# Two of four base tiles with the first x tile, the other two caught up with the second, a fourth x tile taken tile by tile, and a last group in halves

## The chip, the cores and the metric
The kernel runs on all 8 cores of one Trainium2 chip, each on its own 2048 of the 16384 rows of x, with no exchange between cores. The time is the device time in microseconds of the slowest core. Each core has TensorE (matmuls into 8 PSUM banks of 128 x 512 f32), VectorE (DVE), ScalarE (ACT), GpSimd (POOL), the sync engine (SP), which here only issues transfers, and 16 DMA engines.

## The reference
```python
xn = layernorm(x)                                  # x: 2 x 8192 x 4096, eps 1e-5, no affine
w_masked = weight * elem_mask                      # 32x32 blocks whose mask sum is > 0
s = einsum('bsk,nk->bsn', xn, w_masked)            # 4096 x 4096
y = einsum('bth,oh->bto', xn, W_base) + b_base     # 4096 x 4096
z = einsum('bth,erh->bter', xn, lora_A[active])    # 4 active experts of rank 8
contribs = einsum('bter,eor->bteo', z, lora_B[active]) * 2.0
logits = (einsum('bth,eh->bte', xn, router_W) + router_b)[..., active]
alpha = softmax(log(domain_prior[active] + 1e-12) + logits)
g = silu(y + einsum('bteo,bte->bto', contribs, alpha))
out = x + s * g
```

## The kernel before
**Tiles.** A core's 2048 rows of x are four x tiles t = 0 to 3 of 512 rows (the moving operand, `xq(t, kc)`). All of x stays in SBUF as bf16 (`xn`). The 4096 output features are 32 tiles of 128 (i = 0 to 31), for the masked weights (s tiles) and for the base weights (y tiles, here also base tiles). One group, s or y of (i, t), is 32 matmuls of 512 columns over the 32 chunks kc of K, into one PSUM bank. So the fixed work is 32 x 4 x 2 x 32 matmuls. The normalization is not applied to x: the products are of raw x, and VectorE corrects each bank with the mean (`mbc`), the reciprocal deviation (`rbc`) and the sum of the weight tile (`wbs`, `wms`), in `y_evac` (L852 on) and `s_evac` (L870 on).

**Startup.** The first three base tiles (0, 1, 2, in `wbuf`) and base tile 3 (in `wb3`, the space of the staging slots 2 and 3) are multiplied while x arrives. GpSimd issues 82 loads that convert f32 to bf16 on the way: 64 pieces of x (t, j), j = 0 to 15, of two chunks each; 16 quarters of base tiles; gathers of the LoRA weights (`gather_a`, `gather_b(0)`). At most six are in flight: load n waits until load n - 6 has landed (`turn`). The order stands twice, in `cast_positions` and in the GpSimd program. TensorE follows with `y_pair(t, j)` (L400 on): six matmuls, three base tiles by the two chunks of piece (t, j). In the phases t = 1 to 3, `y3_chunks` (L413 on, matmul L420) adds tile 3 with the x tile before.

**Statistics.** The router logits, the LoRA products and the sums of x come from `stat_group(t, g)` (L431), eight chunks each, into the bank `misc`. ScalarE squares every piece of x (`square`, L1099), VectorE adds the squares (`add_squares`, L754, L757, L759), `sq_sum` (L439) sums them over partitions. Then VectorE and TensorE alternate: `fin_stat`, `transposes` (L445), `fin_mean`, `bcast_mean` (L451), `fin_rstd`, `mean_evac` (L826), `fin_alpha`, `bcast_rstd` (L455), `rstd_evac`, `zw_rows` (L460), `fin_zw` (L850), and the LoRA matmuls (`lora`, L466) that close a y bank. All of these steps of a tile t share `misc` and one another's places, and stand in the hand-written order of each engine's program, hooked to the piece j of the next x tile. `tile_sum` (L486) sums a startup weight tile by matmuls of one column; VectorE copies the sum out (`sums_evac`, L704).

**The s tiles.** SP loads f32 weights and int32 masks in quarters of 512 KB into four staging slots (`ring`, whose order is in `ring_positions`). VectorE reduces mask blocks (`mask_red`, L714), TensorE spreads the sums (`mask_sum`, L496), VectorE makes the 0/1 values (`texp_evac`, L724) and multiplies the weights with them into `wbuf` (`wm_mult`, L742). The tiles s(0) to s(3) reuse the buffers of base tiles 0 to 2; `wm_mult` of them waits for `u_done`, which TensorE signals at the end of each x tile's three groups. The s groups (`s_chunks`, L508) and, from tile 4 on, the y groups (`y_group`, L518) then run one after another to the end. After each s group: `s_evac` on VectorE, `add_res` on GpSimd (L1189), `store` on ScalarE's queue. `scale_g` on GpSimd (L1183) multiplies each SiLU result (ScalarE, L1114) with `rbc`. `bank_plan` gives each group one of seven banks, in the order of the groups' starts, and the number of evacuations to wait for.

## Time and profile before
| | us |
|---|---|
| median of 3 runs | 1882.08 (1880.69 to 1884.75) |
| the profiled execution, device time | 1880.43 |
| its span (slowest core, core 5) | 1878.8 |
| spans of the 8 cores | 1870.8 to 1878.8 |
| TensorE busy | 1836.7 (98%) |
| VectorE, POOL, ScalarE busy | 1254.6, 391.6, 279.6 |
| DMA traffic | 284.61 MB, mean 151 GB/s |
| mean granted TensorE clock | 0.995 |

Times in the rows are microseconds from the start of the span of core 5. A row of a timeline has the start, the duration, the engine, the line, the operation with its tiles, and in brackets how long the engine had stood idle and what ended that. A matmul's duration includes its way through the array; the distance of two matmuls' starts is what one costs. L-numbers are lines of the kernel before.

### The profile page before, as it was taken

The numbers are of one execution on the slowest core, as the hardware profiler recorded it, in microseconds if no ns is written. First come the engines' busy times: TensorE is split into PE (matmuls) and PEld (weight loads), VectorE is DVE, ScalarE is ACT, GpSimd is POOL, SyncE is SP. The second block draws the span as 40 slices with busy tenths as digits, with TensorE's granted clock in tenths as the row PEclk, the third lists the DMA queues.
The fourth block names the chain that finished last, engine by engine and source line by source line (L and its number), as shares of the span: only waits on it lengthen the run. The fifth ranks groups of instructions, "written<-read, shape, count | busy, mean of one in ns | idle before, by whom it ended". The sixth has DMA issues, their size and how long they took to land.

```text
span 1878.8 us, 27438 instructions; the slowest of 8 cores (1870.8 to 1878.8 us)
## 1 busy us (share of the span) xinstructions
PE 1836.7 (98%) x8956; PEld 827.2 (44%) x8956; DVE 1254.6 (67%) x2029; ACT 279.6 (15%) x321; POOL 391.6 (21%) x345
## 2 busy tenths in 40 slices
...
GB/s 144 148 175 89 214 245 175 159 151 133 137 168 157 164 150 127 143 157 169 157 153 138 143 147 162 158 160 149 134 140 168 158 158 150 132 142 161 163 152 34
DMA packets 102956, 284.61 MB, mean 151 GB/s; under 512 B 11808, under 2 KB 11936, under 8 KB 102816
## 3 DMA queue, kind: packets, MB, share of 16 engines
...
## 4 chain that ended last, share of the span: by engine, by line
PE 94%; DMA 4%; DVE 1%; issue 1%; ACT 0%; POOLq 0%; DVEq 0%; ACTq 0%; SPq 0%
PE pb L508 47%; PE pb L518 41%; PE pb L407 2%; DMA xn<-xa 2%; DMA wbuf<-wbp 2%; PE pb L420 1%; PE pb L466 1%; DMA lbp<-bp,gidx 1%; PE pb L431 1%; PE pb L486 0%; DMA stage<-wp 0%; DVE wbuf L742 0%; PE pb L439 0%; DVE mbc L826 0%; PE pb L496 0%
## 5 line engine op out<-in xcount | busy, mean ns | idle before, releaser
L508 PE MATMUL pb<-xn,wbuf 128*128 128x512 bf16 x4096 | 891.3, 379 | 0.0
L518 PE MATMUL pb<-xn,wbuf 128*128 128x512 bf16 x3584 | 781.4, 379 | 0.0
L508 PEld LDWEIGHTS pb<-xn,wbuf 128*128 128x128 bf16 x4096 | 397.9, 98 | 475.4 <-issue 0.4
L518 PEld LDWEIGHTS pb<-xn,wbuf 128*128 128x128 bf16 x3584 | 346.2, 98 | 416.1 <-issue 6.3
L1189 POOL TENSOR_TENSOR xres<-xres,gbuf 128x512 f32<-128x512 f32 x128 | 191.4, 1496 | 739.6 <-DVE gbuf L882 739.6
L664 DVE TENSOR_TENSOR sb<-wbuf 128x512 f32<-128x512 bf16 x224 | 209.5, 935 | 155.7 <-ACT wbuf L1091 114.1
L1183 POOL TENSOR_TENSOR gbuf<-gbuf,rbc 128x512 f32<-128x512 f32 x128 | 152.4, 1192 | 643.0 <-ACT gbuf L1114 643.0
L1114 ACT ACTIVATE gbuf<-gbuf,cf_sb 128x512 f32<-128x512 f32 x128 | 92.1, 722 | 858.9 <-DVE gbuf L868 851.0
L1091 ACT CAST wbuf<-stage 128x1024 bf16<-128x1024 f32 x112 | 116.4, 1042 | 595.3 <-issue 525.3
L742 DVE TENSOR_TENSOR wbuf<-stage,texp 128x1024 bf16<-128x1024 f32 x128 | 159.9, 1254 | 3.0 <-DMA stage<-wp 2.2
L667 DVE TENSOR_TENSOR sb<-sb 128x256 f32<-128x256 f32 x224 | 142.5, 636 | 24.0 <-DVE sb L664 0.9
L714 DVE TENSOR_REDUCE pooled<-stage 128x32 bf16<-128x1024 int32 x128 | 154.4, 1212 | 0.2 <-issue 0.2
L877 DVE SCALAR_TENSOR_TENSOR sb<-mbc,wms,pb 128x512 f32<-128x512 bf16 x128 | 95.3, 745 | 80.4 <-PE pb L508 61.3
L864 DVE SCALAR_TENSOR_TENSOR gbuf<-mbc,wbs,pb 128x512 f32<-128x512 bf16 x128 | 95.6, 747 | 65.4 <-PE pb L518 36.5
L407 PE MATMUL pb<-xn,wbuf 128*128 128x512 bf16 x384 | 101.5, 405 | 31.3 <-DMA xn<-xa 18.9
L882 DVE TENSOR_TENSOR gbuf<-sb,gbuf 128x512 f32<-128x512 f32 x128 | 89.4, 699 | 22.5 <-DVE sb L877 22.5
L868 DVE TENSOR_TENSOR gbuf<-gbuf,rbc 128x512 f32<-128x512 f32 x128 | 88.6, 692 | 13.3
L407 PEld LDWEIGHTS pb<-xn,wbuf 128*128 128x128 bf16 x384 | 36.3, 102 | 83.1 <-issue 51.0
L704 DVE COPY wms<-pb 128x1 f32<-128x1 f32 x32 | 5.0, 158 | 100.1 <-PE pb L480 96.0
L678 DVE TENSOR_TENSOR wred<-wred,sb 128x128 f32<-128x128 f32 x168 | 49.1, 292 | 18.2 <-DVE sb L675 1.1
L675 DVE TENSOR_TENSOR sb<-sb 128x128 f32<-128x128 f32 x168 | 49.1, 292 | 17.5
L1099 ACT ACTIVATE xres<-xn 128x1024 bf16<-128x1024 bf16 x43 | 45.3, 1055 | 47.0 <-DMA xn<-xa 35.4
(111 smaller groups left out, 399.8 us busy)
## 6 DMA issues: line engine op xcount, KB each, us to landing
stage<-mkp SPq DMA_DIRECT2D x128, 512.0 KB, 4.4
stage<-wp SPq DMA_DIRECT2D x128, 512.0 KB, 4.7
stage<-wbp SPq DMA_DIRECT2D x112, 512.0 KB, 3.8
xres<-xa ACTq DMA_DIRECT2D x128, 256.0 KB, 3.1
out<-xres ACTq DMA_DIRECT2D x128, 256.0 KB, 2.2
...
stage<-wbp POOLq DMA_DIRECT2D x4, 256.0 KB, 11.0
```

The source lines that it names most:

```text
L407: mm = eng.matmul(bank("y", i, t)[:], y_tile(i)[:, kc * 128:(kc + 1) * 128], xq(t, kc), start=kc == 0, stop=False)
L508: mm = eng.matmul(bank("s", i, t)[:], w[:, kc * 128:(kc + 1) * 128], xq(t, kc), start=kc == 0, stop=kc == NK - 1)
L518: mm = eng.matmul(bank("y", i, t)[:], w[:, kc * 128:(kc + 1) * 128], xq(t, kc), start=False, stop=kc == NK - 1)
L664: eng.tensor_tensor(sb[:], buf[:, o:o + 512], buf[:, o + 512:o + 1024], ALU.add).then_inc(tree_d, 1)
L667: eng.tensor_tensor(sb[:, 0:256], sb[:, 0:256], sb[:, 256:512], ALU.add).then_inc(tree_d, 1)
L714: eng.tensor_reduce(ov, iv, AX.X, ALU.add).then_inc(ring_us[slot("m", i, q)], 1)
L742: eng.tensor_tensor(o, i1, i2, ALU.mult).then_inc(ring_us[s], 1)
L864: eng.scalar_tensor_tensor(gs(i, t), mbc[:, col(t)], wbs[:, i:i + 1], bank("y", i, t)[:], ALU.mult, ALU.add).then_inc(evac_d, 1)
L877: eng.scalar_tensor_tensor(sb[:], mbc[:, col(t)], wms[:, i:i + 1], bank("s", i, t)[:], ALU.mult, ALU.add).then_inc(evac_d, 1)
L1091: eng.copy(y_tile(i)[:, quarter(q)], ring[s]).then_inc(ring_us[s], 1)
L1183: eng.tensor_tensor(gs(i, t), gs(i, t), rbc[:, col(t)], ALU.mult).then_inc(gr_d, 1)
L1189: eng.tensor_tensor(xres[m % NX][:], xres[m % NX][:], gs(i, t), ALU.add).then_inc(radd_d, 1)
```

## The change
1. **Startup.** Only base tiles 0 and 1 are multiplied with x tile 0. The quarters of tile 2 are loaded behind x(0,11), x(0,15), x(1,1) and x(1,2), those of tile 3 behind x(1,4), x(1,6), x(1,8) and x(1,10) (before: x(1,1), (1,3), (1,5), (1,7)). New, `y2_first` multiplies tile 2 with x tile 0: 16 chunks ahead of x(1,0), 8 each behind x(1,2) and x(1,3). The sum of tile 2 moves behind piece 9 of t = 1, that of tile 3 behind piece 12, right ahead of a wait for its copy. Tile 3 with x tile 0 takes the pieces 5 to 12, four chunks each; parts of tile 3 with x tiles 1 and 2 move forward to the ends of t = 1 and t = 2.
2. **The fourth x tile.** Instead of three tiles piece by piece, tiles 0 and 3 go with the arriving pieces, then tile 1 and tile 2 whole (`y_chunks`). The statistics of x tile 2 stand in this, those of x tile 3 behind tile 1. `u_done` is signalled per base tile, so `wm_mult(0, ..)` waits for tile 0 alone.
3. **VectorE.** `texp_evac(0)` moves from piece 10 to piece 13 of t = 3, evacuations of x tile 2 to the pieces 11 to 13; two of the mask products move ahead of the last squares.
4. **Slots.** The last two weight quarters of s(0) use slots 2 and 3.
5. **The end.** The last s group is two halves of 256 columns (`last_halves`, the second into `misc`), and VectorE does its residual sum too (`last_evac`); two stores of half the size.

```diff
-    order = [0, 1] * 4 + [0] + [2, 3, 1, 0] * (3 * NN)
+    order = [0, 1, 0, 1, 0, 1, 0, 2, 3] + [1, 0, 2, 3] * (3 * NN)
...
-                for i in range(NI):
+                for i in range(2 if t == 0 else NI):
...
+        def last_halves():
+            i, t = NN - 1, NT - 1
+            w = s_tile(i)
+            bank_free(eng, "s", i, t)
+            eng.wait_ge(ws_d, sum_s(i) + 1)
+            for dst, h in ((bank("s", i, t), slice(0, 256)), (misc, slice(256, 512))):
+                for kc in range(NK):
+                    mm = eng.matmul(dst[:, h], w[:, kc * 128:(kc + 1) * 128],
+                                    xq(t, kc)[:, h], start=kc == 0, stop=kc == NK - 1)
+                mm.then_inc(s_cl, 1)
...
+                if t == 1:
+                    if j in (2, 3):
+                        y2_first(8 * j, 8 * j + 8)
+                    if 5 <= j <= 12:
+                        y3_chunks(0, 4 * (j - 5), 4 * (j - 4))
+                elif j < 6:
+                    y3_chunks(t - 1, 20 + 2 * j, 22 + 2 * j)
...
+                if j == 12 and t == 1:
+                    lora(3, 0, False).then_inc(y_cl, 1)
+                    eng.wait_ge(ws_d, 3)
+                    tile_sum(misc[:, 257:258], wb3, 0, NK)
...
                 if j == 12:
                     if t == 1:
                         eng.wait_ge(ws_d, NU)
-                    if t == 3:
-                        eng.wait_ge(texp_d, 1)
                     stat_group(t, 0)
...
+        for j in range(NP):
+            y_chunks(0, 2 * j, 2 * j + 2)
+            y3_chunks(3, 2 * j, 2 * j + 2)
+            if j < 6:
+                y3_chunks(2, 20 + 2 * j, 22 + 2 * j)
...
-                if j == 10 and t == 3:
+                if t == 3 and j == 13:
                     texp_evac(0)
-                if 9 <= j <= 11:
-                    y_evac(j - 9, t - 1)
+                    wm_mult(0, 0)
+                if t == 3 and j == 14:
+                    wm_mult(0, 1)
+                if t < 3 and j in (9, 10, 11, 13):
+                    y_evac(3 if j == 13 else j - 9, t - 1)
+                if t == 3 and 11 <= j <= 13:
+                    y_evac(j - 11, 2)
...
-                eng.wait_ge(u_done, NT)
+                eng.wait_ge(u_done, i + 1)
...
+            for n, (src, h) in enumerate(((bank("s", i, t), slice(0, 256)),
+                                          (misc, slice(256, 512)))):
+                eng.wait_ge(s_cl, m + 1 + n)
+                eng.scalar_tensor_tensor(sb[:, h], mbc[:, col(t)][:, h], wms[:, i:i + 1],
+                                         src[:, h], ALU.mult, ALU.add).then_inc(last_d, 1)
+                eng.wait_ge(last_d, 3 * n + 1)
+                eng.tensor_tensor(gs(i, t)[:, h], sb[:, h], gs(i, t)[:, h], ALU.mult
+                                  ).then_inc(last_d, 1)
+                eng.wait_ge(last_d, 3 * n + 2)
+                eng.tensor_tensor(xres[m % NX][:, h], xres[m % NX][:, h], gs(i, t)[:, h], ALU.add
+                                  ).then_inc(last_d, 1)
```

TensorE from the last two pieces of the first x tile to the second piece of the second, before (`castN_landed` is the landing of a load, numbered modulo six):

```order
L407 MATMUL pb<-xn,wbuf 128x512 [waits cast3_landed]
L407 MATMUL pb<-xn,wbuf 128x512 x5
L407 MATMUL pb<-xn,wbuf 128x512 [waits cast4_landed]
L407 MATMUL pb<-xn,wbuf 128x512 x5
L407 MATMUL pb<-xn,wbuf 128x512 [waits lz_step_done,asum_done,cast5_landed]
L407 MATMUL pb<-xn,wbuf 128x512 x5
L431 MATMUL pb<-xn,lbp 64x512 x8
L407 MATMUL pb<-xn,wbuf 128x512 [waits cast1_landed]
L407 MATMUL pb<-xn,wbuf 128x512 x5
```

and with the change (L409 is `y_pair`, L427 `y2_first`, L447 `stat_group`):

```order
L409 MATMUL pb<-xn,wbuf 128x512 [waits cast1_landed]
L409 MATMUL pb<-xn,wbuf 128x512 x3
L427 MATMUL pb<-xn,wbuf 128x512 [waits lz_step_done,asum_done,wsum_evacuated,cast1_landed]
L427 MATMUL pb<-xn,wbuf 128x512 x7
L427 MATMUL pb<-xn,wbuf 128x512 [waits cast2_landed]
L427 MATMUL pb<-xn,wbuf 128x512 x7
L409 MATMUL pb<-xn,wbuf 128x512 [waits cast3_landed]
L409 MATMUL pb<-xn,wbuf 128x512 x5
L447 MATMUL pb<-xn,lbp 64x512 x8
L409 MATMUL pb<-xn,wbuf 128x512 [waits cast5_landed]
L409 MATMUL pb<-xn,wbuf 128x512 x5
```

The last piece of the first tile has four matmuls instead of six, and two times eight matmuls of tile 2 stand ahead of x(1,0), the second eight behind a load of their own.

TensorE in the fourth x tile, from the mask's matmul to the first statistics group, before:

```order
L496 MATMUL pb<-pooled,cb_sb 128x128 [waits ring1_consumed,ring0_consumed]
L407 MATMUL pb<-xn,wbuf 128x512 [waits cast5_landed]
L407 MATMUL pb<-xn,wbuf 128x512 x5
L420 MATMUL pb<-xn,stage 128x512 x2
L407 MATMUL pb<-xn,wbuf 128x512 [waits cast0_landed]
L407 MATMUL pb<-xn,wbuf 128x512 x5
L420 MATMUL pb<-xn,stage 128x512 x2
L431 MATMUL pb<-xn,lbp 64x512 [waits texp_done,fin_step_done]
L431 MATMUL pb<-xn,lbp 64x512 x7
```

and with the change (L436 is `y3_chunks`, L418 `y_chunks`, L482 `lora`, L512 `mask_sum`; the last L418 are tile 2):

```order
L436 MATMUL pb<-xn,stage 128x512 x2
L418 MATMUL pb<-xn,wbuf 128x512 [waits bank_evacuated]
L418 MATMUL pb<-xn,wbuf 128x512 x3
L482 MATMUL pb<-zwd,lbp 128x512 [waits fin_step_done]
L482 MATMUL pb<-zwd,lbp 128x512 x3
L418 MATMUL pb<-xn,wbuf 128x512 x8
L512 MATMUL pb<-pooled,cb_sb 128x128 [waits ring1_consumed,ring0_consumed]
L418 MATMUL pb<-xn,wbuf 128x512 x20
L447 MATMUL pb<-xn,lbp 64x512 [waits texp_done,fin_step_done]
L447 MATMUL pb<-xn,lbp 64x512 x7
L418 MATMUL pb<-xn,wbuf 128x512 [waits bank_evacuated]
L418 MATMUL pb<-xn,wbuf 128x512 x7
```

The wait for texp stood behind 16 matmuls that follow the mask's matmul, among the arriving pieces; it now stands behind 20, after all pieces and after tile 1, with the LoRA matmuls of x tile 2 just ahead.

VectorE up to texp in the fourth x tile, before, from the first evacuation of x tile 2 (L864, L868):

```order
L864 SCALAR_TENSOR_TENSOR gbuf<-mbc,wbs,pb0 128x512 [waits y_closed,fin_step_done,wsum_evacuated]
L868 TENSOR_TENSOR gbuf<-gbuf,rbc 128x512 [waits bank_evacuated]
L757 TENSOR_TENSOR xres2<-xres2,xres1 128x512 [waits square_done,squares_added]
L759 TENSOR_TENSOR xres2<-xres2,xres1 128x512 [waits half_added]
L724 TENSOR_SCALAR texp<-pb7 128x128 [waits mask_mm_done]
L864 SCALAR_TENSOR_TENSOR gbuf<-mbc,wbs,pb1 128x512 [waits y_closed,fin_step_done,wsum_evacuated]
L868 TENSOR_TENSOR gbuf<-gbuf,rbc 128x512 [waits bank_evacuated]
```

and with the change, from the squares of x(3,11) (L831, L833; L938 and L942 are the evacuations, L798 is texp, L816 the mask product):

```order
L831 TENSOR_TENSOR xres2<-xres2,gbuf 128x512 [waits square_done,squares_added]
L833 TENSOR_TENSOR xres2<-xres2,gbuf 128x512 [waits half_added]
L938 SCALAR_TENSOR_TENSOR gbuf<-mbc,wbs,pb1 128x512 [waits y_closed,fin_step_done,wsum_evacuated]
L942 TENSOR_TENSOR gbuf<-gbuf,rbc 128x512 [waits bank_evacuated]
L828 TENSOR_TENSOR sqx<-xres0 128x512 [waits square_done,square_mm_done]
L938 SCALAR_TENSOR_TENSOR gbuf<-mbc,wbs,pb2 128x512 [waits y_closed,fin_step_done,wsum_evacuated]
L942 TENSOR_TENSOR gbuf<-gbuf,rbc 128x512 [waits bank_evacuated]
L831 TENSOR_TENSOR sqx<-sqx,xres1 128x512 [waits square_done,squares_added]
L833 TENSOR_TENSOR sqx<-sqx,xres1 128x512 [waits half_added]
L798 TENSOR_SCALAR texp<-pb7 128x128 [waits mask_mm_done]
L816 TENSOR_TENSOR wbuf0<-stage,texp 128x1024 [waits ring1_landed,texp_done,startup_y_done]
```

Ahead of texp stood one evacuation and the squares up to x(3,10); now two evacuations and the squares up to x(3,13) do.

## Rows read from the trace of the kernel before

**Rows 1.** Windows: length, busy of PE, PEld, DVE, ACT, POOL, PEclk, DMA share, GB/s
```profile
200.00:1878.00 1678.00, 1672.95 (x8044) 756.97 (x8041) 1143.98 (x1780) 197.73 (x228) 333.69 (x249) 1.00 0.49 152
```

**Rows 2.** Timeline of TensorE, end of the kernel: start, duration, instruction
```profile
1859.62 13.33 PE L508 MATMUL pb<-xn,wbuf 128*128 128x512 bf16 x61
```

**Rows 3.** Waits of TensorE, 0 to 240 us: total, times, longest
```profile
PE pb L407 <- DMA xn<-xa: 18.9, 6, 11.0
PE pb L407 <- DMA wbuf<-wbp: 12.4, 6, 3.5
PE pb L455 <- DVE ss L831: 3.6, 3, 1.6
PE pb L451 <- DVE xres L807: 1.1, 1, 1.1
```

**Rows 4.** Timeline of TensorE, startup: start, duration, instruction, idle before and its releaser
```profile
71.09 2.72 PE L407 MATMUL pb<-xn,wbuf 128*128 128x512 bf16 x6 [3.29 <-DMA xn<-xa]
...
86.29 1.45 PE L407 MATMUL pb<-xn,wbuf 128*128 128x512 bf16 x6 [0.42 <-DMA xn<-xa]
...
88.23 1.46 PE L407 MATMUL pb<-xn,wbuf 128*128 128x512 bf16 x6
```

**Rows 5.** Timeline of GpSimd, startup: when it issues the loads of x
```profile
66.56 0.53 POOL L1200 DMA_DIRECT2D xn<-xa  x1 [1.58 <-DMA xn<-xa]
...
86.70 0.53 POOL L1200 DMA_DIRECT2D xn<-xa  x1 [0.62 <-DMA xn<-xa]
88.41 0.54 POOL L1200 DMA_DIRECT2D xn<-xa  x1 [1.18 <-DMA xn<-xa]
...
91.07 0.53 POOL L1200 DMA_DIRECT2D xn<-xa  x1 [1.03 <-DMA xn<-xa]
```

**Rows 6.** Timeline of TensorE, fourth tile: transposes and the broadcast of rstd
```profile
150.01 0.98 PE L445 MATMUL pb<-cf_sb,sb 128*128 128x40 f32 x8
...
158.00 0.38 PE L455 MATMUL pb<-sb,cb_sb 128*128 128x512 bf16 x1 [1.62 <-DVE ss L831]
```

**Rows 7.** Timeline of VectorE, 146 to 208 us
```profile
151.10 0.16 DVE L794 TENSOR_SCALAR nm<-pb 128x4 f32<-128x4 f32 x1 [0.86 <-PE pb L445]
...
157.17 0.69 DVE L826 CAST mbc<-pb 128x512 bf16<-128x512 f32 x1
...
161.93 0.42 DVE L759 TENSOR_TENSOR lbp<-lbp,xres 128x512 bf16<-128x512 bf16 x1
...
163.44 0.69 DVE L850 CAST zwd<-pb 32x512 bf16<-32x512 f32 x1
...
167.75 1.38 DVE L757 TENSOR_TENSOR xres<-xres 128x512 bf16<-128x512 bf16 x1
```

**Rows 8.** Timeline of ScalarE, the square of x(3,10)
```profile
165.44 1.04 ACT L1099 ACTIVATE xres<-xn 128x1024 bf16<-128x1024 bf16 x1
```

**Rows 9.** Timeline of GpSimd, the products in the fourth tile's phase
```profile
167.24 2.90 POOL L1183 TENSOR_TENSOR gbuf<-gbuf,rbc 128x512 f32<-128x512 f32 x2 [0.41 <-ACT gbuf L1114]
```

**Rows 10.** Windows, TensorE: length, busy us (count), granted clock, DMA share, GB/s
```profile
66.00:71.00 5.00, 1.79 (x8) 0.96 1.07 175
71.00:74.00 3.00, 2.91 (x9) 0.50 1.10 119
...
1876.00:1878.00 2.00, 0.00 (x0) 0.57 0.34 129
```

**Rows 11.** Timeline of the tail; last line: tile sb, ns min/median/max
```profile
1873.27 0.75 DVE L877 SCALAR_TENSOR_TENSOR sb<-mbc,wms,pb 128x512 f32<-128x512 bf16 x1 [5.29 <-PE pb L508]
1874.19 0.69 DVE L882 TENSOR_TENSOR gbuf<-sb,gbuf 128x512 f32<-128x512 f32 x1 [0.17 <-DVE sb L877]
1875.08 1.26 POOL L1189 TENSOR_TENSOR xres<-xres,gbuf 128x512 f32<-128x512 f32 x1 [5.64 <-DVE gbuf L882]
...
L667 DVE TENSOR_TENSOR sb<-sb x224: 424/426/1304, 287.7 to 1845.0; 128x256 f32<-128x256 f32 x112
```

**Rows 12.** Timeline of VectorE, the copy of a tile's sum
```profile
93.80 0.16 DVE L704 COPY wbs<-pb 128x1 f32<-128x1 f32 x1 [0.48 <-PE pb L486]
```

More of the change, by code:

```diff
@@ L86, in cast_positions @@
             put("a")
+        if q > 1:
+            put("wb", 2, q - 2)
     for j in range(NP):
@@ L90, in cast_positions @@
             put("b", 0)
-        if j in (1, 3, 5, 7):
-            put("wb", 3, j // 2)
+        if j in (1, 2):
+            put("wb", 2, 1 + j)
+        if j in (4, 6, 8, 10):
+            put("wb", 3, j // 2 - 2)
     for t in (2, 3):
@@ L104, in bank_plan @@
     starts, evacs = [], []
-    for t in range(NT):
-        starts += [("y", i, t) for i in range(NI)]
-        if t > 0:
-            starts.append(("y", 3, t - 1))
-    starts.append(("y", 3, 3))
+    for t in range(NT - 1):
+        starts += [("y", i, t) for i in range(NU)]
+    starts += [("y", i, 3) for i in (3, 0, 1, 2)]
     for t in range(NT - 1):
@@ L408, in y_pair, with y_chunks, y2_first @@
                                     xq(t, kc), start=kc == 0, stop=False)
-                    if kc == NK - 1 and i == NI - 1:
-                        mm.then_inc(u_done, 1)
+        def y_chunks(i, k0, k1):
+            for kc in range(k0, k1):
+                if i == 0 and kc % 2 == 0:
+                    cast_done(eng, "x", 3, kc // 2)
+                if kc == 0:
+                    bank_free(eng, "y", i, 3)
+                mm = eng.matmul(bank("y", i, 3)[:], y_tile(i)[:, kc * 128:(kc + 1) * 128],
+                                xq(3, kc), start=kc == 0, stop=False)
+            if k1 == NK:
+                mm.then_inc(u_done, 1)
+        def y2_first(k0, k1):
+            for kc in range(k0, k1):
+                if kc % 8 == 0:
+                    cast_done(eng, "wb", 2, kc // 8)
+                eng.matmul(bank("y", 2, 0)[:], y_tile(2)[:, kc * 128:(kc + 1) * 128],
+                           xq(0, kc), start=kc == 0, stop=False)
         def y3_chunks(t, k0, k1):
@@ L527, in tensor_program @@
                     eng.wait_ge(init_c, 32)
-                for i in range(NI):
+                for i in range(2):
                     tile_sum(pb[6][:, i:i + 1], y_tile(i), 2 * j, 2 * j + 8, opens=i == 0)
@@ L548, in tensor_program @@
                 sq_sum(0, (j - 9) // 2)
-        for t in range(1, NT):
-            done = 0
+        for t in range(1, NT - 1):
             for j in range(NP):
@@ L555, in tensor_program @@
                     eng.wait_ge(as_d, 1)
+                    eng.wait_ge(ws_d, 2)
+                    y2_first(0, 16)
                 y_pair(t, j)
-                more = max(0, (j - 3) * NK // 12) if t == 1 else 2 * j + 2
-                if more > done:
-                    y3_chunks(t - 1, done, more)
-                    done = more
+                if t == 1:
[5 more added lines that the diff above has]
+                    y3_chunks(t - 1, 20 + 2 * j, 22 + 2 * j)
                 if j == 0:
@@ L953, in vector_program @@
             add_squares(0, j)
-        eng.wait_ge(ws_mm, NI)
-        eng.tensor_copy(wbs[:, 0:NI], pb[6][:, 0:NI]).then_inc(ws_d, NI)
+        eng.wait_ge(ws_mm, 2)
+        eng.tensor_copy(wbs[:, 0:2], pb[6][:, 0:2]).then_inc(ws_d, 2)
         for j in range(14, 16):
@@ L960, in vector_program @@
                 add_squares(t, j)
-                if j == 0 and t > 1:
-                    y_evac(3, t - 2)
                 if j == 1:
```

117 lines of the change are left out of this document (84 added, 33 removed).

## The prediction

> **What bounds the kernel now.** I read the windows by stage first. From 200 us on TensorE is busy for 1672.95 of 1678 us at the full clock [rows 1], and the list of TensorE's waits has nothing in it after 200 us. The rate there is 61 matmuls of 512 columns in 13.33 us, 0.216 us each with the filling of the array taken off [rows 2]. So the time is TensorE's fixed work plus what it stands still: the change pays only where it removes idle time, time at the low clock, or the tail behind the last matmul. The reader is to see three places. Waits on loads come to 18.9 + 12.4 = 31.3 us [rows 3], all before 87 us, 11.0 us of them ahead of the first matmul. The statistics of one x tile, which ping-pong between VectorE and TensorE, cost L455 3.6 us and L451 1.1 us [rows 3]; of these 4.7 us some 4.4 stand between 150 and 200 us, 1.62 of them at 158.00 [rows 6]. And the tail is 5.8 us: the last matmul ends at 1872.95, the span at 1878.8.
>
> **Start: the last load that TensorE waits for.** Of the 31.3 us only the last wait counts, since an earlier one is swallowed by a later one. It is the matmul group at 86.29 [rows 4], for the ninth half-megabyte piece of the second x tile, x(1,8). The group for x(1,9) starts at 88.23 [rows 4] with its piece landed at 87.9: GpSimd issues load n+6 when load n has landed, about 0.5 us later, so the issues at 86.70, 88.41 and 91.07 [rows 5] give the landings of x(1,8), x(1,9) and x(1,11), loads 42, 43 and 45 of 82, as 86.2, 87.9 and 90.6. The change reorders loads and leaves none out. It takes three quarters of tile 2 from ahead of x(0,15), but puts all of them ahead of x(1,3), where TensorE now also multiplies tile 2 with 32 chunks. Ahead of x(1,8) stand 40 loads instead of 42, ahead of x(1,9) 42 instead of 43, ahead of x(1,11) 45 as before. The work ahead of x(1,9) is 96 + 54 + 16 = 166 chunks instead of 96 + 54 + 13 = 163, and 32 one-column sums fewer. So x(1,9) starts at the landing of load 42, 86.2 instead of 88.23: 2.0 us, and the work left behind it is the same within 0.2 us. I take **2.0 us gained**. Lower end: from x(1,2) on (load 31, landed at 66.0 by the issue at 66.56 [rows 5]) the chain of groups that catch up reaches x(1,9) at about 86.0, so there is almost no slack, and a low clock or a late load there takes it all: -0.3 us. Upper end 3.3 us, if loads of base tiles take longer than those of x (one of them, moved behind x(1,9), may be worth 2.7 instead of 1.7 us).
>
> **New wait for the tile sum.** In the second tile's phase the sum of tile 3 now stands directly ahead of a wait for VectorE to copy it out, since the statistics reuse that bank. The same copy starts 0.48 us after VectorE ran idle for it and takes 0.16 us [rows 12]; before, two groups of matmuls covered it. Drain, copy and signal: **0.5 us lost** (0.3 to 1.5, if VectorE's squares are late).
>
> **Between the fourth tile's start and the first s tile.** Count from the end of the four transposes (150.82; they start at 150.01 [rows 6] and the next matmul starts 0.8 us later). VectorE's path from there to the signal for L455 is unchanged: its first operation at 151.10, the mean copied out at 157.17 [rows 7], TensorE's L455 at 158.00 [rows 6]: 7.18 us. TensorE now has 27 matmuls to cover it, 5.8 us; wait 1.35 us (1.62 before). VectorE then goes on to the copy at 163.44 [rows 7], done at +13.3; TensorE is there at +12.9: 0.4 us.
> The larger item comes behind. TensorE issues 4 LoRA matmuls and 28 chunks (7.0 us) and at +20.4 waits for texp, the 0/1 mask of the first s tile, which VectorE has after the squares of x(3,13), behind two evacuations. From +13.3 that is: six steps of squares, two with one add and four with two, of 0.42 us and 0.1 us apart [rows 7], 5.2 us; two evacuations of 0.75 + 0.69 us [rows 11], 3.0 us; 0.85 us until ScalarE has squared x(3,10), whose square starts at 165.44 and takes 1.04 [rows 8]; texp 0.25 us. That is +22.6, a wait of 2.2 us, if nothing slows VectorE. But ScalarE's SiLUs of finished tiles set off GpSimd's products right here, two in 2.90 us at 167.24 [rows 9], and the add at 167.75 that meets them takes 1.38 instead of 0.42 us [rows 7]. Six such products fall in this stretch and about three and a half of them meet an add: 0.9 us each, 3.1 us. VectorE is then at +25.6 and TensorE waits **5.2 us** (2.2 to 6.3). Before, texp stood three steps of squares and one evacuation earlier in VectorE's queue, right behind the add at 167.75, and came in time.
> The Trainium skill says the same of the mechanism (SBUF — State Buffer, "Who interferes with whom": VectorE and GpSimd share one pair of ports under an exclusive lock, which a two-input VectorE operation on SBUF takes too). It would hold the second operation of an evacuation as well; by that rule alone the wait would be the full 6.3 us and the time 1885.0.
> Behind this wait the other 2.8 us of L451 and L455 go. They arose because four mask products of the first s tile, one with a wait for its load, stood in VectorE's queue among the last statistics. Now these are done some 10 us behind texp, while TensorE has 12 us of work to the last squares; from the transposes' end to L455 (now L471) VectorE needs about 5.3 us without them, and TensorE has 24 chunks, 32 sums and one broadcast, 6.2 us. Sum of this stretch: 4.4 before, 1.35 + 0.4 + 5.2 now, **2.55 us lost**.
> **Clock.** After 3.29 us without a load TensorE's clock stood at the lower level, 0.50, for the stretch 71 to 74 [rows 4, 10], and after the last matmul the mean of 1876 to 1878 is 0.57 [rows 10], low from 1876.3, 3.3 us behind its end. A wait of 5.2 us should do the same: 3.4 us at half rate, as at 71 (3.0 us of that stretch and, by the 0.96 of 66 to 71, 0.4 us ahead of it), so **1.7 us lost** (0 if the wait stays under 3 us, 3.4 if the low stretch is twice as long).
> **Tile 1.** VectorE comes out of this some 6 us later against TensorE: its weights for s tile 1 are masked at about +18 to +20 after its first s evacuation, TensorE wants the third quarter at +18.9. **0.5 us lost** (0 to 2).
>
> **Tail.** Now 0.75, 0.69 and 1.26 us on VectorE and GpSimd with gaps [rows 11], 3.4 us from the last matmul to the store. After: three VectorE operations on 256 columns; an f32 sum of that size has a median of 0.426 us [rows 11], so 0.3 + 0.45 + 0.43 + 0.43 + gaps 0.4 = 2.0 us. The first half is finished under the second half's matmuls, and 64 matmuls of 256 columns cost what 32 of 512 do. With 0.1 us off a store of half the size: **1.4 us gained** (1.0 to 1.9).
>
> **Sum.** +2.0 - 0.5 - 2.55 - 1.7 - 0.5 + 1.4 = -1.85 us: 1882.3 against the profiled execution's 1880.43, which is 1.65 us below the median of the runs. Against the median of 1882.08 that is **1883.9**. A measurement of this kernel can tell about 0.2%, 3.8 us, from no change.
>
> **Rivals.** A, the forecast: a wait on texp of some 5 us with a fall of the clock, against gains at both ends: 1883.9, own range 1880 to 1887, chance 0.52. For it: the slowed adds of [rows 7, 9]; against: their overlap depends on phases that move.
> B: VectorE meets few of GpSimd's products, the wait on texp is 2.2 to 3 us and the clock stays up. Gives back 2.6 + 1.7: 1879.6, and 1877.5 with the full 3.3 us at the start. Chance 0.26; decided by whether texp comes before +23.5. Half of this case is over 0.2% faster.
> C, slower: TensorE, fed two matmuls per chunk in the first tile, idles between loads and takes a low clock into the catch-up of tile 2. The 32 chunks of tile 2 and the groups from x(1,2) on then run at half rate. It decides from about 4 us of low clock behind x(1,2): the start gains nothing or loses 0.5 us, 1886.3; if the low stretch after texp is also twice as long, 1888. Rows for it: the 0.50 at 71 to 74 in just this place [rows 10]; against: while it is behind, TensorE works without gaps, which brings the clock back. Chance 0.16.
> D: the change does what its description says, the first tile no longer waits for tile 2, and a fuller share of that arrives: three loads of 1.7 us ahead of x(0,15). Then 1880.8. Against: x(1,9) and x(1,11) are not moved by it. Chance 0.06.
> Faster by over 0.2%: half of B and a little of D and A, 0.18. Slower by over 0.2%: most of C and the upper tail of A, 0.22. Within 0.2%: 0.60. The range from 1878.0 to 1888.0 leaves out a fifth.
>
> **What would show it.** Start: the last wait on a load at x(1,7) to x(1,9), at 84 to 86.5 us; a last wait at x(1,11) or none after 70 us would be wrong. Tile sum: a wait of TensorE on the copy of wbs of about 0.5 us near 98. Texp: a wait at stat_group(3,0) of some 5 us near 175, and 0.50 for the granted clock right behind it; no wait of L467 and L471 for the last tile. Tail: 4.4 us from the last matmul to the end. The prediction is wrong if the texp wait is absent, if a new wait stands between 195 and 250 us of more than 2 us, or if the steady part, from 250 us on, changes.

## The result and the profile after

| | before | after |
|---|---|---|
| median, first series (us) | 1882.21 | 1885.63 (1883.57 to 1886.86) |
| ratio, 95% interval | 1 | 1.0020 (1.0012 to 1.0028) |
| the same kernels once more (e12) | 1883.31 | 1888.03 |
| ratio, 95% interval | 1 | 1.0027 (1.0016 to 1.0038) |
| profiled execution, device time | 1880.43 | 1885.81 |
| its span (slowest core) | 1878.8 (core 5) | 1884.3 (core 2) |

The change makes the kernel slower by 3.4 to 4.7 us. Medians, and the means over spans further down, leave out executions in which one die ran at a lower clock.

TensorE's waits in the first 260 us of the changed kernel (core 2), in the columns of [rows 3]:

```profile
PE pb L409 <- DMA xn<-xa: 22.4, 5, 10.9
PE pb L409 <- DMA wbuf<-wbp: 6.7, 4, 2.3
PE pb L447 <- DVE texp L798: 5.8, 1, 5.8
PE pb L524 <- DVE wbuf L816: 2.9, 3, 1.7
PE pb L471 <- DVE ss L905: 1.2, 1, 1.2
PE pb L512 <- DVE pooled L788: 0.7, 1, 0.7
PE pb L447 <- DVE wbs L778: 0.5, 1, 0.5
PE pb L482 <- DVE zwd L924: 0.3, 1, 0.3
```

Where before had 4.7 us of waits on VectorE, there are now 11.4: texp's 5.8 and five smaller ones. The same waits in TensorE's timeline, in order:

```profile
86.36 1.46 PE L409 MATMUL pb<-xn,wbuf 128*128 128x512 bf16 x6 [0.71 <-DMA xn<-xa]
...
98.53 1.05 PE L447 MATMUL pb<-xn,lbp 128*64 128x512 bf16 x8 [0.52 <-DVE wbs L778]
...
162.27 0.38 PE L471 MATMUL pb<-sb,cb_sb 128*128 128x512 bf16 x1 [1.19 <-DVE ss L905]
...
168.54 1.02 PE L482 MATMUL pb<-zwd,lbp 32*128 32x512 bf16 x4 [0.28 <-DVE zwd L924]
...
181.52 1.92 PE L447 MATMUL pb<-xn,lbp 128*64 128x512 bf16 x8 [5.76 <-DVE texp L798]
183.37 2.37 PE L418 MATMUL pb<-xn,wbuf 128*128 128x512 bf16 x8
185.67 1.05 PE L447 MATMUL pb<-xn,lbp 128*64 128x512 bf16 x8
...
229.36 1.89 PE L524 MATMUL pb<-xn,wbuf 128*128 128x512 bf16 x8 [0.90 <-DVE wbuf L816]
232.98 1.89 PE L524 MATMUL pb<-xn,wbuf 128*128 128x512 bf16 x8 [1.73 <-DVE wbuf L816]
235.18 1.89 PE L524 MATMUL pb<-xn,wbuf 128*128 128x512 bf16 x8 [0.32 <-DVE wbuf L816]
...
248.89 0.22 PE L512 MATMUL pb<-pooled,cb_sb 128*128 128x128 bf16 x1 [0.66 <-DVE pooled L788]
```

The statistics group behind the texp wait takes 1.92 us, the next one 1.05: the clock is down to its lower level, 1.2 instead of 2.4 GHz, and up again at 185.67. On all eight cores that wait is 5.75 to 5.86 us and the group 1.92; the eight matmuls behind it, 1.90 us at the full clock, take 2.35 to 3.59. The windows of TensorE, in the columns of [rows 1], show the low stretch, and that nothing is lost after 260 us:

```profile
181.50:185.70 4.20, 4.18 (x18) 1.48 (x19) 3.99 (x6) 0.00 (x0) 0.00 (x0) 0.66 0.25 56
...
260.00:1878.00 1618.00, 1618.00 (x7754) 733.82 (x7753) 1105.58 (x1738) 194.62 (x224) 313.71 (x232) 1.00 0.50 151
```

VectorE ahead of texp, and later around s tile 1; below it GpSimd's products of the same time (compare [rows 7, 9]):

```profile
170.91 0.46 DVE L831 TENSOR_TENSOR xres<-xres 128x512 bf16<-128x512 bf16 x1 [1.01 <-ACT xres L1195]
...
172.47 0.73 DVE L831 TENSOR_TENSOR xres<-xres,gbuf 128x512 bf16<-128x512 bf16 x1 [0.56 <-ACT gbuf L1195]
173.31 1.19 DVE L833 TENSOR_TENSOR xres<-xres,gbuf 128x512 bf16<-128x512 bf16 x1
...
175.39 0.93 DVE L942 TENSOR_TENSOR gbuf<-gbuf,rbc 128x512 f32<-128x512 f32 x1
176.25 1.37 DVE L828 TENSOR_TENSOR sqx<-xres 128x512 bf16<-128x512 bf16 x1
...
178.38 1.05 DVE L942 TENSOR_TENSOR gbuf<-gbuf,rbc 128x512 f32<-128x512 f32 x1
...
179.87 1.19 DVE L833 TENSOR_TENSOR sqx<-sqx,xres 128x512 bf16<-128x512 bf16 x1
180.98 0.28 DVE L798 TENSOR_SCALAR texp<-pb 128x128 bf16<-128x128 f32 x1
...
210.07 0.70 DVE L924 CAST zwd<-pb 32x512 bf16<-32x512 f32 x1 [3.09 <-PE pb L476]
...
212.66 4.59 DVE L788 TENSOR_REDUCE pooled<-stage 128x32 bf16<-128x1024 int32 x4
...
227.99 1.22 DVE L816 TENSOR_TENSOR wbuf<-stage,texp 128x1024 bf16<-128x1024 f32 x1 [1.78 <-DMA stage<-wp]
```

```profile
171.50 2.73 POOL L1285 TENSOR_TENSOR gbuf<-gbuf,rbc 128x512 f32<-128x512 f32 x2 [0.40 <-ACT gbuf L1210]
...
176.18 1.16 POOL L1285 TENSOR_TENSOR gbuf<-gbuf,rbc 128x512 f32<-128x512 f32 x1 [0.40 <-ACT gbuf L1210]
```

Four adds take 0.73, 1.19, 1.37 and 1.19 instead of 0.42 us, and two second halves of evacuations 0.93 and 1.05 instead of 0.69: together 3.4 us. A SiLU alone does not do it: the add at 169.48, beside the SiLU at 169.08 and ahead of GpSimd's first product at 169.95, took 0.42. Another 1.57 us VectorE stands idle for ScalarE's squares (1.01 and 0.56), which share ScalarE with the SiLUs.

The tail, against [rows 11]:

```profile
1872.92 7.15 PE L536 MATMUL pb<-xn,wbuf 128*128 128x256 bf16 x64
...
1880.17 0.48 DVE L968 SCALAR_TENSOR_TENSOR sb<-mbc,wms,pb 128x256 f32<-128x256 bf16 x1 [1.96 <-PE pb L536]
1880.76 0.42 DVE L971 TENSOR_TENSOR gbuf<-sb,gbuf 128x256 f32<-128x256 f32 x1
1881.29 0.42 DVE L974 TENSOR_TENSOR xres<-xres,gbuf 128x256 f32<-128x256 f32 x1
```

The last matmul ends at 1880.07 and the span at 1884.3: 4.2 us, where before had 5.8.

### The profile page after: what moved, and what is told of

It reads as the page before. It is cut to its first block, busy times and chain, and to the rows that moved or that the text cites. A ratio compares the mean times of both kernels' runs of the same rounds, so it can differ in the third digit from the quotient of the medians.

```text
span 1884.3 us, 27512 instructions; the slowest of 8 cores (1877.6 to 1884.3 us)
## 1 busy us (share of the span) xinstructions
PE 1839.1 (98%) x8988; PEld 830.4 (44%) x8988; DVE 1254.5 (67%) x2034; ACT 279.2 (15%) x321; POOL 392.0 (21%) x344
## 4 chain that ended last, share of the span: by engine, by line
PE 91%; DMA 5%; DVE 2%; issue 2%; POOL 0%; ACT 0%; DVEq 0%; POOLq 0%; ACTq 0%; SPq 0%
PE pb L524 45%; PE pb L545 41%; DMA wbuf<-wbp 2%; DMA xn<-xa 2%; PE pb L409 1%; PE pb L436 1%; PE pb L447 1%; DMA stage<-wp 1%; PE pb L482 1%; PE pb L418 1%; PE pb L536 0%; DVE pooled L788 0%; PE pb L502 0%; DVE gbuf L938 0%; PE pb L455 0%
## 5 line engine op out<-in xcount | busy, mean ns | idle before, releaser
L524 PE MATMUL pb<-xn,wbuf 128*128 128x512 bf16 x4064 | 885.5, 379 | 2.9 <-DVE wbuf L816 2.9
L545 PE MATMUL pb<-xn,wbuf 128*128 128x512 bf16 x3584 | 781.4, 379 | 0.0
L524 PEld LDWEIGHTS pb<-xn,wbuf 128*128 128x128 bf16 x4064 | 394.5, 98 | 475.1 <-issue 5.2
L545 PEld LDWEIGHTS pb<-xn,wbuf 128*128 128x128 bf16 x3584 | 346.1, 98 | 416.1 <-issue 6.3
L816 DVE TENSOR_TENSOR wbuf<-stage,texp 128x1024 bf16<-128x1024 f32 x128 | 159.8, 1251 | 3.7 <-DMA stage<-wp 2.7
L938 DVE SCALAR_TENSOR_TENSOR gbuf<-mbc,wbs,pb 128x512 f32<-128x512 bf16 x128 | 95.6, 747 | 51.1 <-PE pb L545 32.5
L956 DVE TENSOR_TENSOR gbuf<-sb,gbuf 128x512 f32<-128x512 f32 x127 | 87.9, 692 | 22.7 <-DVE sb L951 22.7
L942 DVE TENSOR_TENSOR gbuf<-gbuf,rbc 128x512 f32<-128x512 f32 x128 | 89.5, 699 | 14.0 <-DVE gbuf L938 0.9
L409 PE MATMUL pb<-xn,wbuf 128*128 128x512 bf16 x256 | 70.1, 412 | 29.4 <-DMA xn<-xa 22.4
L409 PEld LDWEIGHTS pb<-xn,wbuf 128*128 128x128 bf16 x256 | 23.9, 102 | 66.1 <-issue 45.7
L1195 ACT ACTIVATE xres<-xn 128x1024 bf16<-128x1024 bf16 x43 | 45.2, 1054 | 51.3 <-DMA xn<-xa 42.2
```

What stands on the lines that cost most here:

```text
L409: mm = eng.matmul(bank("y", i, t)[:], y_tile(i)[:, kc * 128:(kc + 1) * 128], xq(t, kc), start=kc == 0, stop=False)
L524: mm = eng.matmul(bank("s", i, t)[:], w[:, kc * 128:(kc + 1) * 128], xq(t, kc), start=kc == 0, stop=kc == NK - 1)
L545: mm = eng.matmul(bank("y", i, t)[:], w[:, kc * 128:(kc + 1) * 128], xq(t, kc), start=False, stop=kc == NK - 1)
L816: eng.tensor_tensor(o, i1, i2, ALU.mult).then_inc(ring_us[s], 1)
L938: eng.scalar_tensor_tensor(gs(i, t), mbc[:, col(t)], wbs[:, i:i + 1], bank("y", i, t)[:], ALU.mult, ALU.add).then_inc(evac_d, 1)
```

## The experiments

Each run stands beside runs of the kernel before on the same chip. The last column is finer than the median of the slowest core: the spans of all eight cores, averaged over cores and executions, less the same mean of before (1877.94 for e1 to e4, 1878.03 for e5 to e8, 1878.24 for the rest). A single execution's mean scatters by some 0.6 us.

| run | median | before | ratio (95%) | mean span less before's |
|---|---|---|---|---|
| e12, the changed kernel | 1888.03 | 1883.31 | 1.0027 (1.0016 to 1.0038) | +4.5 |
| e1, old start | 1887.71 | 1883.11 | 1.0024 (1.0012 to 1.0036) | +5.0 |
| e2, texp early | 1879.61 | 1883.11 | 0.9981 (0.9971 to 0.9991) | -3.0 |
| e3, SiLUs late | 1881.44 | 1883.11 | 0.9991 (0.9980 to 1.0002) | -1.2 |
| e4, old tail | 1889.38 | 1883.11 | 1.0036 (1.0023 to 1.0050) | +6.6 |
| e5, texp and masks early | 1878.08 | 1883.48 | 0.9968 (0.9952 to 0.9985) | -4.2 |
| e6, e5 without the bubble | 1877.06 | 1883.48 | 0.9965 (0.9952 to 0.9977) | -4.8 |
| e7, more cover | 1879.91 | 1883.48 | 0.9980 (0.9971 to 0.9990) | -2.9 |
| e8, before with the new tail | 1882.70 | 1883.48 | 0.9995 (0.9986 to 1.0005) | -1.3 |
| e9, texp one step earlier | 1887.07 | 1883.31 | 1.0021 (1.0010 to 1.0032) | +3.5 |
| e10, texp two steps earlier | 1883.18 | 1883.31 | 1.0002 (0.9992 to 1.0012) | +0.2 |
| e11, e6 with two masks early | 1877.32 | 1883.31 | 0.9971 (0.9959 to 0.9982) | -5.1 |

**e1: the old start in the changed kernel.** Tile 2 is loaded and multiplied with the first x tile again:

```diff
-                for i in range(2 if t == 0 else NI):
+                for i in range(NI):
...
-                    eng.wait_ge(ws_d, 2)
-                    y2_first(0, 16)
+                    eng.wait_ge(ws_d, NI)
```

> The changed kernel with the startup of before: three base tiles with x tile 0, the old order of loads, tile 2's sum with the others. All else as changed. Theory 1 (the new order of loads starts the steady part earlier, since x(1,9) is load 42 instead of 43): 2 us slower than the changed kernel, about 1887.6. Rival (the last load that matters comes at the same time, the reordering gives nothing): 1885.6 or less, and the starts of t = 2 on the eight cores agree within 1 us between the two.

Only 0.5 us slower than the changed kernel in the mean of the spans, and not slower at the slowest core (4.6 us above before, e12 4.7). Against the first series it is 1.2 us. The starts of the steady part say the same: the transposes of the third x tile start at 153.64 us in the mean of e1's cores, at 152.18 and 153.62 in the changed kernel and in e12. (Single cores do not agree within 1 us, as the rival's sign had it: they lie between 148.4 and 157.0 in e1.) The start's reordering is worth 0 to 1.2 us, not 2.0.

**e2: texp early.** VectorE makes texp behind the squares of x(3,11), ahead of the evacuations:

```diff
+                if t == 3 and j == 11:
+                    texp_evac(0)
                 if t == 3 and j == 13:
-                    texp_evac(0)
                     wm_mult(0, 0)
```

> The changed kernel with texp_evac(0) two pieces earlier in VectorE's queue (piece 11, ahead of two evacuations and the squares of x(3,12) and x(3,13)), nothing else. Theory 1 (the texp wait of 5.8 us and the 1.6 us of low clock behind it are real losses): the wait falls under 0.8 us, no 0.50 clock near 182, and 5 to 7 us come back, about 1879.5. Rival (VectorE's queue is the bound, and TensorE pays the same later, at L467, L471 or the mask products): the wait moves there, 1884 or more.

TensorE's timeline of e2 at the place of the wait:

```profile
172.89 4.48 PE L418 MATMUL pb<-xn,wbuf 128*128 128x512 bf16 x20
177.30 1.05 PE L447 MATMUL pb<-xn,lbp 128*64 128x512 bf16 x8
178.29 1.90 PE L418 MATMUL pb<-xn,wbuf 128*128 128x512 bf16 x8
```

No wait and no low clock at this place, on any core, and 7.5 us come back, more than the 5 to 7 expected. From the transposes of the third x tile to those of the fourth TensorE takes 37.4 us on every core, in the changed kernel 44.5 to 46.2: 7.9 us more in the mean, 5.8 of them the wait and 2.1 the clock. VectorE's position for this one operation costs more than the whole change loses.

**e3: SiLUs late.** ScalarE does the first seven SiLUs behind the squares of the fourth x tile instead of among them, and so GpSimd's products come later too; VectorE's order is that of the change:

```diff
-                if t == 3 and j >= 9:
-                    silu((j - 9) % 4, (j - 9) // 4)
...
+        for n in range(7):
+            silu(n % 4, n // 4)
         fin_root(3)
```

> The changed kernel with the seven SiLUs of the last x tile's phase moved behind ScalarE's last square, so that GpSimd's products no longer run beside VectorE's squares. Theory 1 (the products hold up the adds, about 3 us of the 5.8): the adds ahead of texp all take 0.42 us, the wait for texp falls to 1 to 2.5 us, the clock stays at 1.00, 1879.5 to 1881. Rival (the queue's length alone makes the wait): the wait stays above 4 us and the time at 1885.

```profile
178.94 1.05 PE L447 MATMUL pb<-xn,lbp 128*64 128x512 bf16 x8 [1.05 <-DVE texp L798]
```

```profile
173.73 0.43 DVE L833 TENSOR_TENSOR xres<-xres,gbuf 128x512 bf16<-128x512 bf16 x1
...
175.65 0.42 DVE L828 TENSOR_TENSOR sqx<-xres 128x512 bf16<-128x512 bf16 x1
```

The adds that took 1.19 and 1.37 us take 0.43 and 0.42 (timelines of e3, core 6), VectorE does not wait for squares, and TensorE's wait is 0.95 to 1.05 us on all cores. So 4.7 of the 5.76 us come from ScalarE's and GpSimd's work of that moment, which e3 moves together, and 1.0 from the queue position alone. The clock stays at 1.00 behind the wait, and 5.7 us come back.

**e4 and e8: the tail taken out of the change, and put alone into the kernel before.** e4 has `s_chunks` and `s_evac` for the last group again, `add_res` on GpSimd and one store; e8 is before with `last_halves`, `last_evac` and two stores.

> The changed kernel with the last s group whole again (32 matmuls of 512 columns, one evacuation, GpSimd's residual sum, one store). Theory 1: 5.8 us from the last matmul's end to the end of the span instead of 4.2, so 1.6 us slower, 1887.2. Rival (64 matmuls of 256 columns and twice the weight loads cost what the tail saves): 1885.6, and the 64 matmuls take over 7.5 us where 32 take 6.9.

> The kernel before with the change's last group alone: two halves of 256 columns, VectorE doing the residual sum, two stores. Theory: from the last matmul to the end of the span 4.2 us instead of 5.8, so 1.6 us faster, ratio 0.9991. Rival, halves cost: 64 matmuls of 256 columns take longer than 32 of 512 (7.15 us in the changed kernel against 6.9 for 32 x 0.216), so a quarter of a microsecond is given back: ratio 0.9993 or nearer to 1.

e4 is 2.1 us above the changed kernel in the mean of the spans, e8 1.3 us below before. The traces are sharper: from the last matmul to the end of the span all eight cores take 4.1 to 4.4 us with the halves (changed kernel, e8) and 5.8 to 5.95 without (before, e4), so 1.6 us. The 64 matmuls of 256 columns take 7.15 us in both kernels, the last 32 of 512 columns 7.07 (before, core 4): the halves cost under 0.1 us. e8's ratio alone could tell neither its theory nor its rival from no change.

**e5: masks early.** Texp early as in e2, and VectorE reduces the masks of s tile 1 around the copy of zw:

```diff
         rstd_evac(3)
+        for q in range(3):
+            mask_red(1, q)
         fin_zw(3)
+        mask_red(1, 3)
...
         s_evac(0, 0)
-        for q in range(4):
-            mask_red(1, q)
```

> The changed kernel with texp made ahead of the evacuations (as in e2) and VectorE's four mask reductions of s tile 1 moved from behind the first s evacuation to around the copy of zw (three ahead of it, where VectorE stood idle 3.1 us in e2, one behind). In e2 the masks were loaded from 184 to 193 us, but reduced at 207.1 to 211.7, and the weights of tile 1, which take their staging slots, were issued from 208.4 on; VectorE waited for them at 221 and 225 us and TensorE for VectorE, 0.2 to 3.4 us by core at 223 to 229. Theory chain: the late weights make the waits of tile 1. The weights are then issued some 5 us earlier, the waits at 223 to 229 go on all cores (under 0.3 us), and the time falls 1 to 2 us below e2: 1877.9 to 1878.9 on the chip where before has 1883.1 and e2 1879.7, ratio 0.9975. Rival, queue: the mask products of tile 1 are late because evacuations stand ahead of them in VectorE's queue. Then the weights land earlier but TensorE's waits on wbuf stay, 1 us or more on half of the cores, and the time is that of e2, ratio 0.998.

When SP issues the loads of tile 1 (masks `mkp`, then weights `wp`), in e2 (core 2) and in e5 (core 6), whose transposes of the fourth x tile start at the same time, 193.24:

```profile
183.89 8.63 SPq L368 DMA_DIRECT2D stage<-mkp  x4
208.40 3.75 SPq L363 DMA_DIRECT2D stage<-wp  x4
```

```profile
183.91 8.64 SPq L368 DMA_DIRECT2D stage<-mkp  x4
202.63 4.56 SPq L363 DMA_DIRECT2D stage<-wp  x4
```

The last mask was asked for by 192.5 us, and such a load lands a median of 4.8 us after its issue (e2); but the weights, which need the masks' slots, wait for VectorE's reductions, which in e2 start at 207.1 (in the changed kernel at 212.66), although VectorE stands idle for 3.09 us just ahead. With the reductions in that gap the weights are asked for 5.8 us earlier, TensorE's waits at L524 for wbuf are gone on all eight cores and 1.2 us come back against e2. One new wait, on every core, is the fourth reduction ahead of the copy of the tile sum (TensorE, e5, core 6):

```profile
207.12 1.02 PE L524 MATMUL pb<-xn,wbuf 128*128 128x512 bf16 x4 [0.88 <-DVE wms L778]
...
215.15 14.18 PE L524 MATMUL pb<-xn,wbuf 128*128 128x512 bf16 x63
```

**e6 and e11: the bubble, and two masks instead of four.** e6 is e5 with the wait for tile 3's sum one piece later; e11 is e6 with two reductions ahead of the copy of zw and two behind the first s evacuation.

```diff
-                if j == 12:
-                    if t == 1:
-                        eng.wait_ge(ws_d, NU)
-                    stat_group(t, 0)
+                if j == 12 and t == 2:
+                    stat_group(2, 0)
+                if j == 13 and t == 1:
+                    eng.wait_ge(ws_d, NU)
+                    stat_group(1, 0)
```

> e5, and the wait for the copy of tile 3's sum moved one piece later in the second x tile, together with the statistics group behind it, so that 14 chunks stand between the sum's matmuls and the wait. Theory: the 0.52 us of TensorE at 94 to 100 us goes and nothing comes in its place, since VectorE copies the sum at once: 0.5 us below e5. Rival: the statistics group that moves meets later steps and a wait of the same size stands at another place; time of e5.

> e6 with only two of the four mask reductions of s tile 1 ahead of the copy of zw, the other two behind the first s evacuation. In e6 the fourth reduction stood ahead of the copy of the first s tile's sum and TensorE waited 0.88 us for it at 202 to 207 us on every core. Theory: that wait goes, the weights of tile 1 still come early enough on most cores, and the time is 0.5 to 0.9 us below e6, ratio 0.996. Rival: the last two weight quarters of tile 1 come 1.5 us later than in e6, and TensorE waits for wbuf again at 223 to 229 us on half of the cores: no gain against e6.

```profile
99.07 0.95 PE L502 MATMUL pb<-cb_sb,stage 128*128 128x1 bf16 x32
99.89 1.46 PE L409 MATMUL pb<-xn,wbuf 128*128 128x512 bf16 x6
```

In e6 (above, TensorE, core 2) nothing stands still behind the sum, on no core, and the mean span falls by 0.55 us: the 0.52 of the bubble. In e11 the wait of 0.88 us is gone everywhere; a wait of 0.32 us at the last quarter of tile 1 and the 0.66 us of L512 stay, and the mean span falls by another 0.4 us, less than the 0.5 to 0.9 expected and no more than two series of this length scatter. The medians of e6 and e11 don't tell them apart. Both are faster than before, e6 by 0.35%, e11 by 0.29%; these are the best versions found.

**e7: more cover.** VectorE as in the change; TensorE does 24 chunks of base tile 2 ahead of its wait:

```diff
+        y_chunks(2, 0, 24)
         eng.wait_ge(texp_d, 1)
         stat_group(3, 0)
-        y_chunks(2, 0, 8)
         stat_group(3, 1)
...
-        y_chunks(2, 8, 16)
...
-        y_chunks(2, 16, 24)
```

> The changed kernel with TensorE's side altered alone: 24 of the 32 chunks of base tile 2 stand ahead of the wait for texp instead of between the statistics groups. VectorE's order stays, texp stays behind two evacuations and the squares of x(3,13). Theory A: the 5.76 us are VectorE being late and can be covered by work that TensorE has anyway. The wait falls by 24 x 0.216 = 5.2 to 0.6 us, the clock stays up, and what follows does not wait, since VectorE is idle 6.5 us ahead of the last statistics: 5.2 + 1.6 = 6.8 us below the changed kernel, 1880 where before has 1883.1, and tile 1 keeps its waits of 1 to 3 us. Rival: VectorE's lateness is carried on: the first weights of s tile 0 and the last statistics wait instead, 2 us or more at the s chunks or the transposes, and the gain is under 4 us.

```profile
184.10 1.92 PE L447 MATMUL pb<-xn,lbp 128*64 128x512 bf16 x16 [0.59 <-DVE texp L796]
```

0.59 to 0.60 us on every core, two groups now in 1.92 us, so the full clock, and 7.4 us back. Only 0.17 us turns up again, at the transposes. VectorE's lateness is not a shortage of VectorE: it stood idle 6.5 us ahead of its last statistics.

**e9 and e10: at what wait does the clock fall?** e9 makes texp behind the evacuation of y(1,2), e10 ahead of it (both at piece 12).

> The changed kernel with texp made one step earlier only, behind the evacuation of y(1,2) and ahead of the squares of x(3,13), which took 1.6 us of VectorE. The wait shrinks from 5.76 to about 4.2 us. Theory: a wait of 4.2 us is followed by the low clock all the same (TensorE stood at the low level after 3.29 us without work at the start of before), so only 1.6 us, or 2.4 if less of it falls at the low level, come back. Rival: the clock falls only for waits of nearly 6 us; then 1.6 + 1.6 = 3.2 us come back.

> The changed kernel with texp made two steps earlier, ahead of the evacuation of y(1,2) too: VectorE reaches it 3.4 us earlier than in the changed kernel. The wait is about 2.3 us. Theory: no low clock behind it, the first statistics group takes 1.05 us instead of 1.92, so 3.4 + 1.6 = 5.0 us come back. Rival: the clock falls after 2.3 us as well, the group takes over 1.5 us, and 3.4 come back.

The waits are 4.1 to 4.2 and 2.3 to 2.4 us. The windows behind them (0.52 and 0.62 are means over both levels of the clock): e9 (core 7); e10, core 1, then core 5:

```profile
180.20:185.50 5.30, 5.26 (x18) 1.69 (x18) 4.99 (x8) 0.00 (x0) 0.73 (x1) 0.52 0.26 62
```

```profile
178.40:182.90 4.50, 4.47 (x18) 1.50 (x18) 4.29 (x6) 1.34 (x2) 2.11 (x2) 0.62 0.00 0
...
178.90:182.90 4.00, 4.00 (x27) 1.54 (x24) 3.79 (x6) 0.93 (x2) 1.71 (x2) 1.00 0.00 0
```

With 37.4 us for the stretch between the transposes and the wait itself taken off, the clock costs, by core:

| wait | kernel | lost to the clock |
|---|---|---|
| 1.0 us | e3 | 0.1 or less on all cores |
| 2.3 us | e10 | 1.7 on six cores, 0.1 on two |
| 4.2 us | e9 | 1.4 to 2.9, mean 2.2 |
| 5.8 us | changed kernel, two executions | 1.4 to 2.9, mean 2.1 |

So both theories on e10 missed: six cores lose about what the rival says, two nothing, as the theory has it, with the same wait. The rival's sign, a first group of over 1.5 us, shows on two of the six cores only (1.68 and 1.70 us); on the other four it takes 1.05 to 1.41, and the eight matmuls behind it are slow on all six, 2.89 to 3.47 instead of 1.90 us. For e9 the theory on the clock held: the stretch between the transposes is 1.5 us shorter than in the changed kernel (43.7 against 45.2 and 45.3), the 1.6 that the wait shrank; in the mean span 1.0 came back.

**e12: the changed kernel again,** unaltered, for the spans of all cores.

> The changed kernel unaltered, so that the span of every core is known for many executions, as it is for e1, e4 and the others, and its time and theirs stand against before alike. Theory: the start's reordering gains 1.5 to 2 us for every core. Then the mean span over the cores is 1.5 us or more below that of e1 (1882.95, with before at 1877.94). Rival: it gains only for the cores that are last, because it takes some of their late loads away; then the mean over the cores is within 0.7 us of e1's and only the slowest core's is lower. The tail term by the same reading: e4's mean (1884.51) less 1.4 to 1.6 would be 1883.0.

It lies 0.5 us below e1 in the mean and not at all at the slowest core, so the theory of 1.5 us for every core falls, and the rival's second half (a gain for the last cores) falls too.

## Why the prediction was right or wrong, point by point

The time came out at 1885.6, inside the range, 1.7 us above the forecast, and the case was A: texp's wait and the clock against gains at both ends. But the loss was forecast at 1.85 us and came out at 3.4 and, in the second series, 4.7. The first ratio lies on the prediction's own bound of 0.2%, the second (1.0027) beyond it; the prediction had 0.60 for a change within that bound and 0.22 for a slower kernel. Term by term, in us:

| term | forecast | measured | from |
|---|---|---|---|
| start | +2.0 | +0.5 (0 to 1.2) | e1, e12 |
| tile sum | -0.5 | -0.5 | 0.52 at 98.53; e6 |
| fourth tile: 4.4 before, now | 1.35 + 0.4 + 5.2 | 1.19 + 0.28 + 5.76 | timeline, all cores |
| clock | -1.7 | -2.1 (1.4 to 2.9 by core) | e2 |
| tile 1 | -0.5 | -1.8 (1.0 to 3.6 by core) | timeline, all cores; e5 |
| tail | +1.4 | +1.6 (spans 1.3 to 2.1) | timeline, all cores; e4, e8 |
| sum | -1.85 | -5.1 | mean span of e12: -4.5 |

**Start: the step that failed.** "It is the matmul group at 86.29", taken as the wait that sets the end of the startup, was read from core 5 alone. The last wait on a load stands elsewhere on the other cores of the same execution: 80.05, 80.17, 74.03, 69.74, 67.21, 86.29, 88.04 and 67.15 us for cores 0 to 7 of before; 72.4 to 87.9 in the changed kernel, and in e12 once 95.9. On core 2 of the changed kernel the step came out as forecast: the last wait is at x(1,9), at 86.36 us (forecast 86.2). But x(1,9) is the last load waited for on three of eight cores there and on four in e12; on the others it is x(1,5), and once x(1,12), the 95.9, which lies beyond x(1,11), the prediction's own sign of being wrong. Up to the transposes of the third x tile TensorE is idle 29.3 us in the mean of before's cores, but 31.5 in e8, whose start is the same: from one execution to the next the start scatters by as much as was to be gained. And the low clock moves. Windows of TensorE, the changed kernel (core 2) and before (core 5):

```profile
0.00:60.00 60.00, 32.67 (x197) 12.68 (x198) 21.87 (x53) 19.45 (x19) 19.45 (x38) 0.83 0.98 139
60.00:96.00 36.00, 33.89 (x193) 15.30 (x191) 19.23 (x49) 14.34 (x17) 10.58 (x20) 1.00 1.06 157
```

```profile
0.00:60.00 60.00, 34.33 (x242) 14.48 (x243) 20.73 (x50) 17.85 (x18) 19.55 (x39) 0.89 0.99 143
60.00:96.00 36.00, 29.97 (x169) 13.57 (x168) 18.47 (x48) 15.84 (x18) 11.02 (x21) 0.95 1.06 150
```

Over the first 60 us the granted clock is 0.85 and 0.86 in the mean of the cores (changed kernel, two executions) against 0.89 and 0.88 (before and e8). From 60 to 96 us it is the other way round, 1.00 on all cores against 0.95 and 0.94. e1, the changed kernel with the old start, has 0.89 and 0.97, so it is the start's reordering that moves the low clock forward. What that costs can be read against e1, which has the same 707 matmuls recorded up to the transposes of the third x tile: e1's cores stand idle 31.9 us and are busy 121.8, those of the changed kernel 29.3 and 30.7 idle, 122.9 and 123.0 busy (means over the cores; e12 the second). So the reordering did take idle time away, 1.2 and 2.6 us, but the same work took 1.2 us longer. e1 is a single execution here, and that the low clock makes all of the 1.2 us is not shown. It is near rival C's cause, TensorE fed less and slower for it, but ahead of the catch-up; the catch-up itself, where C placed its price, runs at the full clock.

**Fourth tile: right, by parts that partly cancelled.** The wait was at the named place, of the named size, behind the named mechanism, and L467 and L471 no longer wait for the last x tile. Unhindered the wait is 1.0 us (e3), where the forecast had 2.2 with 0.85 of waiting for ScalarE in it, so 1.35; the slowed operations came to 3.4 us, as against 3.1 forecast from [rows 7, 9]; and ScalarE's late squares cost 1.6, not 0.85. The prediction's sum left out the evacuations' second operation, and it was slowed, 0.93 and 1.05 for 0.69 us. By the Trainium skill (SBUF — State Buffer, "Who interferes with whom") an operation with two inputs in SBUF contends with one of GpSimd that reads SBUF, and the trace agrees. The 5.76 us lie between the forecast's 5.2 and the 6.3 that the prediction had with this operation held too.

**Clock.** The size was near in the mean (2.1 for 1.7 us), the bound was not: "0 if the wait stays under 3 us" is refuted by e10, six of whose cores lost 1.7 us behind 2.3. Rival B, which had the clock stay up at 2.2 to 3 us, counted on 1.7 us that most cores would have lost all the same; and its way, VectorE meeting few products, did not happen. (B's 1877.5 with the full 3.3 us at the start is a slip: 1879.6 less the other 1.3 us is 1878.3.) Rival D, a fuller share at the start, is refuted by e1.

**Tile 1: undersized.** The prediction saw only VectorE being late against TensorE. e5 shows a chain through the staging slots: masks not reduced, slots not free, weights not loaded until 208.40 in e2, and VectorE idle meanwhile. In e2, where VectorE is free of texp's delay, six of the eight cores still wait 2 us or more in all for tile 1; what ends it is reducing the masks in VectorE's idle time. Its limit, no new wait of more than 2 us between 195 and 250 us, was kept by each wait of the profiled execution (1.73 at most on core 2) and passed by their sum, 3.6 us with L512's; in e12 one core has 2.09 us in one piece.

**Tail.** 4.2 us as against 4.4 forecast, and the halves cost under 0.1 us.
